# Comparing a quad of keys at once when the degree one-hots are built

**Profile.** One profiled execution on the slowest core, in us unless ns is written; L12 is line 12 of the kernel. 1 busy time (PEld: TensorE's weight loads), 2 busy tenths in 40 slices (PEclk: granted clock), 3 DMA queues, 4 the chain that ended last, 5 costly groups with the idle time before them and its releaser, 6 DMA issues. The chain is left out here.

```text
span 5226.8 us, 73359 instructions
## 1 busy us (share of the span) xinstructions
PE 3667.0 (70%) x19983; PEld 2976.8 (57%) x19983; DVE 2306.1 (44%) x4723; ACT 1296.4 (25%) x2394; POOL 2931.9 (56%) x2799
## 2 busy tenths in 40 slices
PE   4665377676775167740998798879967777777777
PEld 3431167663332166640997467767746676566766
DVE  8999633427885022237111123325532224322246
ACT  1110011113554011111112364435521113211134
POOL 2777777775777677743777600001137772477722
PEclk9776655557888555555555899999975557755579
DMA  3003222124887022236756565534422225322255
GB/s 122 3 3 123 72 55 51 47 54 186 311 320 275 13 51 55 53 132 232 241 152 172 168 197 177 184 132 176 176 94 52 55 53 203 139 53 55 55 194 213
DMA packets 335799, 666.38 MB, mean 127 GB/s; under 512 B 181208, under 2 KB 183125, under 8 KB 319977
## 3 DMA queue, kind: packets, MB, share of 16 engines
q1 hardware_dynamic: 150397, 504.57, 27.0%
q0 software_dynamic: 87808, 66.01, 6.9%
q10 hardware_dynamic: 97260, 91.57, 5.1%
HBM read 338.02 MB, written 336.74 MB: 129 GB/s over the span
## 5 line engine op out<-in xcount | busy, mean ns | idle before, releaser
L1050 PE MATMUL e_ring<-e_msgs,e_hot 128*128 x6272 | 1388.1, 423 | 588.8 <-DVEq L979 588.8
L1050 PEld LDWEIGHTS e_ring<-e_msgs,e_hot 128*128 128x128 f32 x6272 | 1352.4, 332 | 626.1 <-issue 626.1
L919 POOL DMA_INDIRECT e_msgs<-y,index_D x784 | 741.6, 946 | 398.2 <-issue 225.3
L971 DVE TENSOR_TENSOR e_hot<-e_nodes,keys_D 128x2048 f32<-128x2048 f32 x147 | 336.9, 2292 | 1108.7 <-SPq L937 1077.0
L1090 ACT COPY e_stage<-e_ring 128x512 f32<-128x512 f32 x196 | 114.9, 586 | 1811.8 <-PE e_ring L1050 1810.7
L599 POOL DMA_INDIRECT list_S<-s_place,s_target x392 | 423.7, 1081 | 212.9 <-issue 118.8
L599 POOL DMA_INDIRECT list_D<-d_place,d_target x392 | 453.0, 1156 | 160.1 <-issue 118.2
L2053 POOL TENSOR_TENSOR n_sq<-n_cent 128x1792 f32<-128x1792 f32 x14 | 44.5, 3175 | 808.9 <-DVE n_cent L1947 808.9
L1200 POOL DMA_INDIRECT m_far<-x,index_S x392 | 404.6, 1032 | 125.4 <-issue 112.2
L919 POOL DMA_INDIRECT e_msgs<-y,index_S x392 | 398.7, 1017 | 135.2 <-issue 111.8
L919 POOL DMA_INDIRECT e_msgs<-x_by_relation,index_D x392 | 374.2, 955 | 134.5 <-issue 111.9
(11 more groups left out here) (366 smaller groups left out, 5824.8 us busy)
## 6 DMA issues: line engine op xcount, KB each, us to landing
x_by_relation<-d_stage SPq DMA_DIRECT2D x98, 1024.0 KB
agg<-e_stage ACTq DMA_DIRECT2D x196, 256.0 KB, 2.1
n_in<-agg SPq DMA_DIRECT2D x42, 896.0 KB, 5.7
n_in<-x SPq DMA_DIRECT2D x42, 896.0 KB, 6.2
x<-n_out SPq DMA_DIRECT2D x28, 896.0 KB, 3.6
m_keyrow<-keys_by_step SPq DMA_DIRECT2D x49, 512.0 KB, 5.5
m_region<-pairs_by_edge SPq DMA_DIRECT2D x49, 512.0 KB, 4.5
messages<-m_region SPq DMA_DIRECT2D x98, 256.0 KB, 2.5
```

Source lines behind the costliest of these rows:

```text
L919: pool.indirect_dma_start(out=msgs[:, (i % HELD) * D:(i % HELD + 1) * D], out_offset=None, in_=source, in_offset=bass.IndirectOffsetOnAxis ...
L971: nc.vector.tensor_tensor(hot[g % 2][:, :, :], bc(nodes[:, 0:P].unsqueeze(1), [P, GS, P]), bc(order["keys"][:, g * GS:(g + 1) * GS].unsque ...
L1050: mm = nc.tensor.matmul(ring[:, bass.ds(bucket, D)], hot[g % 2][:, k, :], msgs[:, bass.ds(tile, D)], start=False, stop=False, skip_group_c ...
```

**Starting point.**

| | us |
|---|---|
| time, median of 3 runs | 5209.79 |
| the runs | 5209.64 to 5239.18 |
| the profiled execution's own time | 5228.52 |
| its span in the profile | 5226.8 |
| span 100 to 200: VectorE / GpSimd / TensorE busy | 97.74 / 77.03 / 67.33 |
| span 500 to 600: VectorE / GpSimd / TensorE busy | 98.10 / 80.81 / 60.44 |
| span 610 to 620: VectorE / GpSimd / TensorE busy | 0.00 / 7.57 / 0.00 |
| first and last start of the 196 + 196 indirect writes of L599 in this stage | 97.1 and 638.9 |

**Computes.**

```python
def _L0_gnn_ref(x, edge_index):
    row, col = (edge_index[0], edge_index[1])          # src, dst
    deg = segment_sum(ones(row.shape[0]), row, num_segments=n)
    deg_inv_sqrt = where(deg > 0, rsqrt(maximum(deg, 1.0)), 0.0)
    norm = deg_inv_sqrt[row] * deg_inv_sqrt[col]
    return segment_sum(x[col] * norm[:, None], row, num_segments=n)
...
x = _layernorm(x + _L0_gnn_ref(x, edge_index))
x = _layernorm(x + _L1_gnn_ref(...))     # a matrix for each of 8 relations
x = _layernorm(x + _L2_gnn_ref(...))     # an MLP for each edge, one for each node
x = _layernorm(x + _L3_gnn_ref(...))     # two GCN convolutions, degrees of dst
```

**Change tried.** Each key is copied once to an f16 tile. Each quad then takes one comparison for the high part and one for the low part, of all four columns, in which the row of numbers is broadcast over the columns and the key along the row. Before, it took one comparison of each part for every column, with the key as a scalar of its partition. The copies stand between the histogram's one-hots and the prefixes.

```diff
+        s_half = sem("half")
...
-        keys = ((flat(K["high_src"]), flat(K["low_src"])), (flat(K["high_dst"]), flat(K["low_dst"])))
+        sides = (("high_src", "low_src"), ("high_dst", "low_dst"))
+        keys = [[sb(f"half_{n}", [P, T], F16)[:, :] for n in names] for names in sides]
...
             for c in range(PARTS):
                 sort.dve_hots(dve, c)
+            for names, halves in zip(sides, keys):
+                for name, half in zip(names, halves):
+                    nc.vector.tensor_copy(half, flat(K[name])).then_inc(s_half, 1)
             sort.dve_prefix(dve)
...
             sort.dve_payload(dve)
+            dve.wait_ge(s_half, 4)
 
             def degree_hots(m):
                 h = m % 2
                 high, low = keys[m // QUADS]
                 if m >= 2:
                     dve.wait_ge(s_deg, m - 1)
-                for j in range(QUAD):
-                    t = m % QUADS * QUAD + j
-                    nc.vector.tensor_scalar(hot_high[h][:, j, :], K["iota16"][:, 0:P], high[:, t:t + 1], None,
-                                            ALU.is_equal)
-                    op = nc.vector.tensor_scalar(hot_low[h][:, j, :], K["iota16"][:, :], low[:, t:t + 1], None,
-                                                 ALU.is_equal)
-                op.then_inc(s_hot, 1)
+                of = slice(m % QUADS * QUAD, (m % QUADS + 1) * QUAD)
+                nc.vector.tensor_tensor(hot_high[h][:, :, :], bc(K["iota16"][:, 0:P].unsqueeze(1), [P, QUAD, P]),
+                                        bc(high[:, of].unsqueeze(2), [P, QUAD, P]), ALU.is_equal)
+                nc.vector.tensor_tensor(hot_low[h][:, :, :], bc(K["iota16"][:, :].unsqueeze(1), [P, QUAD, T]),
+                                        bc(low[:, of].unsqueeze(2), [P, QUAD, T]), ALU.is_equal).then_inc(s_hot, 1)
```

**Predicted.** GpSimd's indirect writes were to end the stage: copies and seven quads delay them 2.2 + 7 x 0.136 = 3.2 us, with VectorE ending at 640.0, before GpSimd's 643.0. So 5209.8 + 3.2 = 5213 us, range 5197 to 5242.

**After the run.** Run time went up by 3.0%.

| | before | after |
|---|---|---|
| time, median of 8 runs, us | 5216.29 | 5377.07 |
| the runs, us | 5207.96 to 5239.18 | 5374.95 to 5386.25 |
| the profiled execution: time / span, us | 5228.52 / 5226.8 | 5365.52 / 5363.8 |

The change makes the kernel slower by 3.0%: the ratio is 1.0303, with a 95% interval of 1.0284 to 1.0322. That is 161 us where the prediction had 3.

What follows compares the result with a forecast made beforehand.

Steps and rivals of the forecast that it cites:

- the new comparisons run at 1.04 ns an element with broadcast inputs, 2464 ns a pair: VectorE's two comparisons a quad: about 150 ns fixed plus 1.04 ns an element, 683 and 1781 ns.
- the eight old comparisons cost the sum of their rows, 2.3 us a quad: VectorE's replaced comparisons: row durations added, 2328 ns a source quad and 2296 ns a destination quad, nearly all fixed cost.
- the 32 forecast: VectorE's end in this stage: 29.8 us from all quads plus 2.2 us of copies, moving it from 608.0 to 640.0.
- the four copies cost 2.2 us: Key copies on VectorE, priced at the comparisons' pace: 4 x 0.56 us, also delaying GpSimd's start.
- GpSimd's 392 writes are paced by their own issue whatever VectorE runs, and end 3 us later: GpSimd's indirect writes release the next stage; they start 3.2 us later and end at about 643.0 instead of 639.8.
- The other side named in the prediction: Slower side: comparisons 25% longer beside GpSimd's descriptor work, VectorE ending near 761, about 5330 us; slower by over 1%: 5%.
- VectorE had 31.8 us of room before the end: In this stage VectorE is nearly full until 608.0 us, while GpSimd's writes end at 639.8 and release the next stage.

**Why the prediction was wrong, and where.**

The prediction was 5213 us, 3 us more than before, in a range of 5197 to 5242; the measured time is 5377 against 5216, a ratio of 1.0303. The main cause: the two broadcast comparisons keep VectorE 0.7 us longer for each of 196 quads than the eight that they replace, and as each of them reads two tensors from SBUF in one long instruction, they also hold up the indirect writes that GpSimd issues beside them, from 1081 to 1441 ns each. With the keys of the same comparisons moved to PSUM, where the comparisons keep their length and no longer hold the writes up, the next stage starts 93.8 us later than before; the change as it was adds 52.7 to that. Together these are 146.5 us at the end of the stage. The span of the profile grows by 137.0, as the rest of the kernel is 9.5 us shorter in that pair of executions.

- **That the new comparisons run at 1.04 ns an element with broadcast inputs, 2464 ns a pair: right.** Their rows have 688 + 1785 = 2473. In the Trainium skill, "VectorE: DVE Perf Modes", section "What auto-detection actually checks", a two-tensor operation gets its faster mode only if every tensor is 16-bit with a step of one; the trace agrees, since the key, which is repeated along the row, leaves 1.04 ns an element; no run here has a comparison of two tensors without such a key.
- **That the eight old comparisons cost the sum of their rows, 2.3 us a quad: this step failed.** In the timeline before, from one quad's first comparison to the next quad's it is 1.58 us. Rows of VectorE reach about 0.08 us into the next instruction, so that eight short rows overstate their cost by 0.6 us and two long ones by 0.16. The quad's difference is 2.30 - 1.58 = 0.72 us and not 0.17, and over both halves VectorE's end moved by 136.3 us (0.69 us a quad over all quads), not by the 32 forecast. The extra time per column was seen; the fixed cost of about 0.22 us a row set against it was too large. By the starts (0.16 us for 128 columns, 0.23 for 392) an old comparison costs about 0.12 us beside its columns, and 0.27 ns a column. The Trainium skill, "Perfetto Trace Analysis", section "Optimizing Scalar/DVE Operations", has the same: the shown latency is about twice the engine's overhead, as its second half overlaps the next instruction, and that overhead is about 60 ns on SBUF. By the starts, a two-tensor comparison here costs 0.067 us beside its elements (0.60 us for 512 and 1.70 for 1568).
- **That the four copies cost 2.2 us: too much.** They take 1.1 us, and they do not delay the quads: the first ranking starts at 75.2 us in both kernels.
- **That GpSimd's 392 writes are paced by their own issue whatever VectorE runs, and end 3 us later: this step failed too.** They ended 146.4 us later, although the idle time between them stayed 0.30 us: 5 us because the first targets came later, 141 because each write took longer. With the same long comparisons and their keys in PSUM, the writes fell to 988 ns and the kernel from 3.0% to 1.65% above the kernel before; with each comparison cut in four, they fell to 1117 ns, though VectorE was busy with them for longer. The Trainium skill, "SBUF — State Buffer", section "Who interferes with whom", says that a VectorE instruction with two SBUF inputs contends with a GpSimd instruction that reads SBUF, and that the holder keeps the port to its end. The trace agrees with both, but for a few writes: of the 296 over 1 us, which read their rows and targets in SBUF, 291 end 0.91 to 0.93 us after VectorE's running instruction gave way, while two waited 6.6 us, through several comparisons.
- **The other side named in the prediction** (the comparisons 25% slower beside GpSimd, 5330 us) had the two engines in each other's way but the wrong one waiting: the comparisons kept their length, and GpSimd lost.
- **That VectorE had 31.8 us of room before the end: right as read**, but a room of 32 us is used up by 0.17 us a quad, so the size of the quad's difference decided whether VectorE would stay within it. The room, too, was made of waits: the old comparisons, of one tensor of SBUF each, held writes up as well. With the keys in PSUM the writes took 988 ns and not 1081, and the last one started at 607.9 us instead of 638.9, though the first started 5 us later.

**What to carry to other kernels.**

Price a run of short VectorE instructions by the distance of their starts in the timeline, not by the sum of their durations: fusing eight into two saves only the fixed part that shows between starts (here about 0.12 us each), and pays for every element at the rate of the new form (here 1.04 ns instead of 0.27). Before one lengthens a VectorE instruction with two SBUF inputs, look at what GpSimd issues beside it, indirect DMAs included: each of those can wait for the whole of the running instruction, and it is mostly the length of one instruction that counts. Short comparisons of one 16-bit tensor of SBUF hold them up too, for less. An input moved to PSUM takes the wait away, and shorter instructions most of it, but neither gives back VectorE's own time: here both stayed slower than the kernel before, by 1.65 and 3.1%.

**What the runs showed of the hardware that was not expected.**

- A GpSimd indirect write, 0.97 us alone, took 1.3 to 2.0 us in the lines above while VectorE ran instructions with two inputs in SBUF, 7.54 and 7.55 in two places, and 0.97 beside a comparison of the same length with its keys in PSUM.
- Instructions with one SBUF input held such writes up too: 1.08 us beside the old comparisons. The mean was 1081 ns with those and 988 with the keys in PSUM, although the latter comparisons ran up to five times as long.
- The granted clock in this stage was 0.62 to 0.79 from 100 to 600 us before the change and 1.00 from 100 to 700 us after it, with TensorE busy 55 to 70% of the time in both; with only the destination half changed it stayed at 0.50 from 400 to 700. From 500 to 600 us VectorE and GpSimd got through the same number of instructions at 0.50 as at 1.00, and one of these two ended last in every kernel.
